# Root additions and shifts of the hyperbolic heads as one instruction per head, with the order of all stages and the places of the passes rewritten

## The chip, the cores and the metric

One Trainium2 chip, all 8 of its cores, each with one row of the batch; no data passes between cores. The metric is the device time in microseconds of the slowest core, with the median over runs. Engines are named as in the profile: PE (matmul), PEld (weight load), DVE (VectorE), ACT (ScalarE), POOL (GpSimd), SP (SyncE, which issues all DMAs here).

## The reference, cut to what matters

```python
x = x + _layernorm(_L0_attn_ref(_layernorm(x), qkv_w, proj_w, proj_b, curvature))
x = x + _layernorm(_L0_ffn_ref(_layernorm(x), W1, b1, W2, b2))   # W1, W2 ternary; relu; d_ff 512
...
# x: (8, 1024, 128), 16 heads of 8 channels, rotary, causal softmax over 1024 keys:
# heads 0-5 _sdpa(q, k, v, 1/sqrt(8)); heads 10-15 the same on normalized q, k with scale sqrt(8)
# heads 6-9:
def _hyp_attn(q, k, v, curv):
    tq = jnp.sqrt(1.0 / curv + jnp.sum(q * q, axis=-1, keepdims=True))
    tk = jnp.sqrt(1.0 / curv + jnp.sum(k * k, axis=-1, keepdims=True))
    inner = jnp.einsum('bhtd,bhsd->bhts', q, k) - tq * jnp.swapaxes(tk, -1, -2)
    arg = jnp.maximum(-curv * inner, 1.0 + 1e-07)
    dis = jnp.sqrt(1.0 / curv) * jnp.arccosh(arg)
    scores = 1.0 / (1e-06 + dis) + causal_bias
    return jnp.einsum('bhts,bhsd->bhtd', jax.nn.softmax(scores, axis=-1), v)
```

## The kernel before

**Tiling.** A core has 1024 tokens, in 8 blocks of 128 and two halves (chunks, c=0 and c=1) of 512 queries. The 16 heads stand in four groups of four: groups 0 and 1 are the plain heads (and two of the normalized), group 2 normalized heads, group 3 the four hyperbolic ones. Scores are computed transposed, keys on the partitions and queries along the row. A step k is one block of 128 keys against the queries of one chunk that may see it. Steps 0 to 3 belong to chunk 0 and have 512, 384, 256 and 128 queries per head; steps 4 to 7 are chunk 1 against the keys of chunk 0, 512 queries each; steps 8 to 11 are again the diagonal ones, 512, 384, 256, 128. With four heads a full step is a tile of 2048 elements per partition.

**Ordinary heads.** `fill` (line 631) computes scores of two or four heads into one of two PSUM tiles psS, ACT takes their exponential into Pt (`ordinary`, line 798), `pv` is the weighted sum on PE into psO (line 643). There are 36 positions: group 2 chunk 0, group 1 chunk 0, group 2 chunk 1 (positions 8 to 15), group 0 chunk 0 (16 to 19), group 1 chunk 1 (20 to 27), group 0 chunk 1 (28 to 35). For groups 0 and 1 the row maximum is taken first: `max` units (PE line 690 into one of two PSUM banks psM, DVE reduction line 1047), then `m_split` (lines 1094 to 1103, five small DVE operations that wait for each other, of which L1094, L1098 and L1103 read two tiles in SBUF), a transpose on PE and a copy `mts` (line 1108), and then SP writes one row set per head into QA by DMA (line 598). Position 20 waits for the maxima of `mts1` of chunk 1, position 28 for those of `mts0` of chunk 1, which are the last maxima of the kernel (`m_split0` of chunk 1).

**Hyperbolic heads.** Each step k runs through a chain on its tile Rt[k % 4]: `hs` (PE line 663, DVE clamp into Ut line 967), `hv` (DVE line 974, u(u+2), two inputs in SBUF), `h_ln` and `h_root` (ACT lines 803 and 807, the square root), **add_root** (line 460: Rt = Rt + Ut), `h_cosh` (ACT line 811, logarithm), **distance** (line 464: one instruction per head, since the factor rcv differs by head), `h_lnd` and `h_inv` (ACT lines 815 and 819), **shift** (line 471: Rt = Rt - mB, mB the row maxima of the same scores, made by `max_h`, `hm_*`, `mth`, `mb`), on diagonal steps a mask on POOL (line 1286), `h_exp` (ACT line 826) and `h_pv` (PE). The three passes in bold run on POOL unless the table CHOICE has a 1 at k, when they run on DVE.

**Order.** `ORDER` is one written list of all 454 stages, and every engine walks it from its start to its end and issues its own part of each stage, so the list fixes the order on each engine; a pass stands at the place of h_root, h_cosh or h_inv. The engines are tied to each other by semaphores alone. SP waits in order too (`held`), with the DMAs of `part`, `hterm`, `load`, `mts` and `c_out`.

**The end.** The closing stages (`yT`, `proj`, `c_mid`, `c_norm`, `cT`, `f1`, `f2`, `c_out`) run on four pieces of the tokens: piece 0 is chunk 0, pieces 1 to 3 are the parts of chunk 1, of 2, 1 and 1 blocks. Pieces 1 to 3 need the last weighted sums of group 0 and of the hyperbolic group.

Of the kernel before, what the change touches and what calls it, by code (L numbers as in the profile page):

```python
# [168 lines left out]


ORDER = """
a_stats*2 a_norm*2 fills xT qkv*4 n_power square xT n_root qkv*2 n_scale qkv*2 split*2 part*2 w_abs n_term square
n_term hterm w_tern n_power n_root load n_scale w_tot split*2 part hterm part hs*5 fill*2 hv hs max_h*5 hs h_ln max1*3
max_h*4 max1 hs h_root hs h_cosh hv h_ln max_h*2 hs hv h_root fill*2 max1 pv h_ln fill hm_u max1 hm_root hm_dist hs
hm_split h_root h_ln load hv m_split1 pv*2 h_cosh load h_lnd load h_cosh fill max_h mts1 max_h*2 hs*3 fill h_root fill
mth max0*2 h_lnd*2 h_cosh mb*2 h_inv fill hs fill pv mb*2 h_inv*2 oev max0*2 h_lnd fill*2 pv max_h h_inv max_h pv
max_h*3 h_exp hs fill ot max_h fill max0 pv*2 hs*2 h_exp max_h*2 fill hs fill oev h_pv hv pv fill hv fill h_pv h_ln
fill max_h h_root fill pv*2 ot max1 max0 h_ln max0*3 h_root max0*2 fill max0 fill max_h*2 pv h_exp max_h hs*3 h_exp
max_h*3 fill*2 hs m_split0 h_cosh*2 max1 h_pv*2 mts0 hv pv fill*2 pv hs*2 h_ln max_h*2 pv*2 hs*2 h_root max_h*3 h_lnd
max_h fill*2 oev max_h*2 h_lnd max_h max0 fill*2 max1*2 hm_root max1 pv hm_u h_cosh max1 hm_dist h_ln hv hm_split  # L180
h_root fill h_lnd max1 fill h_inv max1*3 pv mth hs*2 max1*4 m_split1 mb*2 h_cosh mts1 mb*2 pv h_inv hs h_lnd h_inv
oev_h ot fill*2 pv oev max0*2 fill max0 pv max0 fill max0*3 pv h_exp*2 ot_h max0 hs fill h_pv fill*2 hv hs*3 h_inv
h_exp fill max0 h_ln h_root h_exp max0*2 h_pv max0*7 fill hs max0 ot h_ln fill hv pv*2 max0*4 fill max0*2 h_root
m_split0 yT pv fill*2 mts0 proj h_cosh pv*2 h_cosh h_pv fill*2 pv fill*2 h_lnd fill oev c_mid fill pv hs*2 h_inv hs
fill*2 c_norm h_lnd hv pv cT fill h_pv ot f1 h_inv h_ln*2 hv f1 h_exp f1*2 h_root*2 pv*2 fill*2 h_cosh f2 h_exp fill*2
h_cosh h_pv pv h_pv pv h_lnd h_inv oev_h h_lnd oev fill*2 ot ot_h yT pv*2 h_inv oev h_exp*2 proj h_pv oev_h ot ot_h yT
oev c_mid h_pv oev_h ot ot_h c_norm proj yT cT proj c_mid*2 f1 c_norm*2 f1 f2 cT*2 c_out*2 f1*2 f2*2 c_out*2
"""
# [1150 lines left out]
```

## Time and profile before

| | |
|---|---|
| median of 3 runs | 261.61 us (260.92 to 264.75) |
| the profiled execution, its own time | 264.38 us |
| its span on its slowest core (core 4) | 262.6 us |
| spans of the 8 cores | 255.2 to 262.6 us |
| busy on core 4: PE, DVE, ACT, POOL | 178.7, 195.6, 180.7, 152.1 us |

All rows below are of core 4 unless a line names another. The profiled execution is 1.8 us longer than its span on that core, and 2.8 us longer than the median of the runs. A row of the timeline gives the start and the length of a group of instructions, the engine, the line, the tiles, the count, and in brackets the idle time of the engine just before and what ended it. In a row with a count the length is from the first start to the last end.

### The profile page before, as it was taken

The page shows a single profiled execution, that of the slowest core. Times are in us where ns is not written, and L with a number is a line of the kernel's source. Part 1 is how long each engine was busy: PE and PEld are TensorE (multiplying, and loading weights), DVE is VectorE, ACT ScalarE, POOL GpSimd, SP SyncE. Part 2 cuts the span into 40 slices and gives each one's busy share as a digit, 9 for nine tenths or more (in the row PEclk, how much of TensorE's full clock was granted, in tenths as well). Part 3 has the DMA queues.
Part 4 walks back from the last instruction along what each step waited for, and adds up shares of the span by engine and source line. Part 5 has one row for each costly group of instructions (what it writes and reads, how often), then busy time and mean ns, then how long its engine had stood idle before and what let it go on. Part 6 is the DMA issues. An engine that isn't in the chain of part 4 may idle for free.

```text
span 262.6 us, 3614 instructions; the slowest of 8 cores (255.2 to 262.6 us)
## 1 busy us (share of the span) xinstructions
PE 178.7 (68%) x1099; PEld 78.9 (30%) x1114; DVE 195.6 (74%) x435; ACT 180.7 (69%) x190; POOL 152.1 (58%) x133
## 2 busy tenths in 40 slices
...
GB/s 128 59 25 95 17 138 206 178 150 150 135 36 5 0 0 4 0 0 2 1 1 2 0 0 3 0 1 0 2 1 1 3 0 0 2 0 0 1 2 80
DMA packets 6356, 9.39 MB, mean 36 GB/s; under 512 B 886, under 2 KB 5342, under 8 KB 5762
## 3 DMA queue, kind: packets, MB, share of 16 engines
...
## 4 chain that ended last, share of the span: by engine, by line
PE 36%; DVE 30%; ACT 9%; DMA 9%; issue 7%; POOL 4%; SPq 4%; POOLq 0%; another core or an unknown queue 0%; DVEq 0%; ACTq 0%
DVE mx L1047 10%; PE psO L643 8%; PE psS L631 5%; DMA KA<-k_parts 5%; PE psM L690 5%; DVE Rt L974 4%; PE psM L746 3%; PE psM L618 3%; PE psM L671 3%; PE psM L737 2%; ACT Pt L798 2%; DMA x<-x 2%; PE psM L663 2%; PE psM L693 2%; DVE Ut L967 2%
## 5 line engine op out<-in xcount | busy, mean ns | idle before, releaser
L798 ACT ACTIVATE Pt<-psS 128x1024 f32<-128x1024 f32 (+2 forms) x60 | 53.8, 938 | 28.0 <-PE psS L634 21.2
L1047 DVE TENSOR_REDUCE mx<-psM 128x1 f32<-128x512 f32 (+3 forms) x96 | 59.0, 653 | 11.2 <-PE psM L693 6.6
L690 PE MATMUL psM<-KA,QA 128*128 128x512 bf16 (+3 forms) x111 | 37.3, 367 | 21.8 <-DVE mx L1047 12.1
L471 POOL TENSOR_TENSOR Rt<-Rt,mB 128x2048 f32<-128x2048 f32 (+3 forms) x11 | 39.3, 3580 | 16.3 <-ACT Rt L819 9.4
L631 PE MATMUL psS<-QA,KA 128*128 128x512 bf16 (+3 forms) x141 | 38.8, 358 | 2.1 <-ACT Pt L798 1.6
L460 POOL TENSOR_TENSOR Rt<-Rt,early 128x2048 f32<-128x2048 f32 (+1 forms) x5 | 20.4, 4087 | 25.7 <-ACT Rt L807 25.6
L464 POOL TENSOR_SCALAR Rt<-Rt,rcv 128x512 f32<-128x512 f32 (+3 forms) x36 | 23.0, 638 | 16.7 <-ACT Rt L811 14.4
L643 PE MATMUL psO<-Pt,V 128*32 128x512 f32 (+3 forms) x288 | 31.5, 531 | 0.3 <-ACT Pt L798 0.3
L690 PEld LDWEIGHTS psM<-KA,QA 128*128 128x128 bf16 x120 | 12.2, 105 | 49.2 <-DVE mx L1047 29.2
L663 PE MATMUL psM<-QA,KA 128*128 128x512 bf16 (+3 forms) x45 | 15.2, 390 | 15.4 <-DMA KA<-terms 8.7
L803 ACT ACTIVATE Rt<-Rt 128x2048 f32<-128x2048 f32 (+3 forms) x12 | 17.7, 1491 | 8.2 <-DVE Rt L974 8.2
L811 ACT ACTIVATE Rt<-Rt 128x2048 f32<-128x2048 f32 (+3 forms) x12 | 17.6, 1484 | 4.6 <-POOL Rt L460 4.6
L460 POOL TENSOR_TENSOR Rt<-Rt,Ut 128x512 f32<-128x512 f32 (+2 forms) x5 | 16.0, 3194 | 7.8 <-ACT Rt L807 7.6
L631 PEld LDWEIGHTS psS<-QA,KA 128*128 128x128 bf16 x144 | 14.0, 104 | 21.7 <-issue 12.3
L967 DVE TENSOR_SCALAR early<-psM 128x512 f32<-128x512 f32 x20 | 13.2, 687 | 9.0 <-remote 7.1
L634 PE MATMUL psS<-kb,identb 128*128 128x128 bf16 x96 | 19.3, 235 | 0.0
L826 ACT ACTIVATE Rt<-Rt 128x2048 f32<-128x2048 f32 (+3 forms) x12 | 17.7, 1489 | 1.4 <-POOL Rt L1286 1.3
L815 ACT ACTIVATE Rt<-Rt 128x2048 f32<-128x2048 f32 (+3 forms) x12 | 17.7, 1485 | 1.0 <-POOL Rt L464 0.8
L693 PE MATMUL psM<-kb,identb 128*128 128x128 bf16 x80 | 18.1, 250 | 0.3 <-issue 0.2
L819 ACT ACTIVATE Rt<-Rt 128x2048 f32<-128x2048 f32 (+3 forms) x12 | 17.8, 1493 | 0.0
L807 ACT ACTIVATE Rt<-Rt 128x2048 f32<-128x2048 f32 (+3 forms) x12 | 17.7, 1486 | 0.2
L1223 POOL TENSOR_TENSOR vare_c<-mv_c,epsln 128x1 f32<-128x1 f32 (+2 forms) x12 | 2.5, 210 | 21.6 <-DVE mv_c L946 21.6
...
## 6 DMA issues: line engine op xcount, KB each, us to landing
QA<-q_parts SPq DMA_DIRECT2D x12, 192.0 KB
KA<-k_parts SPq DMA_DIRECT2D x12, 192.0 KB
...
```

The lines of the kernel that those rows point to most:

```text
L460: engine.tensor_tensor(tile(k), tile(k), Ut[k % 2][:, :, 0:span(k)[1]], ALU.add).then_inc(pass_done_by, 1)
L464: last = engine.tensor_scalar(tile(k)[:, h, :], tile(k)[:, h, :], rcv[:, h:h + 1], EPS_HYP, ALU.mult, ALU.add)
L471: engine.tensor_tensor(tile(k), tile(k), mB[:, :, t0 - HALF * c:t0 - HALF * c + w], ALU.subtract).then_inc(sub_done[place("shift", k)], 1)
L631: last = nc.tensor.matmul(o, keys(slot, s), queries(slot, t0, w), start=True, stop=not diag, skip_group_check=True)
L634: last = nc.tensor.matmul(o[:, 0:P], identb, mask_kq, start=False, stop=True, skip_group_check=True)
L643: last = nc.tensor.matmul(psO[32 * h:32 * h + 32, int(g == HYP_GROUP), o:o + w], V[:, s, VW * (G * g + h):VW * (G * g + h) + 32], tile[:, ...
L663: last = nc.tensor.matmul(misc(u)[:, w * h:w * h + w], keys(slot, STEPS[k][1]), queries(slot, t0, w), start=True, stop=True, skip_group_ch ...
L690: last = nc.tensor.matmul(o, queries(s, P * tb, P), KA[:, kh, s, 0:kn], start=True, stop=not diag, skip_group_check=True)
L693: last = nc.tensor.matmul(o[:, kn - P:kn], identb, mask_qk, start=False, stop=True, skip_group_check=True)
L798: nc.scalar.activation(Pt[:, n % PR, hr[0]:hr[1], 0:w], scores_of(i, hr[1] - hr[0], w), ACT.Exp).then_inc(s_free[i % 2], 1)
L967: nc.vector.tensor_scalar(Ut[k % 2][:, h0:h0 + nh, 0:w], misc(u)[:, 0:nh * w].rearrange("p (h t) -> p h t", h=nh), -1.0, ARG_MIN, ALU.mult ...
L1047: nc.vector.tensor_reduce(mx[:, kh, i0:i0 + ns, tb], misc(u)[:, 0:ns * kn].rearrange("p (s k) -> p s k", s=ns), AX.X, ALU.max).then_inc(fr ...
```

## The change

It does four things. `add_root` and `shift` become four instructions, one per head, of 128 to 512 elements, and the semaphore is counted up by the last of them; `distance` stays as it was. The table CHOICE is rewritten: DVE now has add_root of steps 1, 10 and 11 (before 1 and 10), distance of steps 7, 8, 10 and 11 (before 7, 8, 9) and shift of steps 1, 6 and 10 (before 5). The list ORDER is rewritten as a whole, with the same stages. Nothing else is changed; the values computed are the same.

```diff
 CHOICE = {
-    "add_root": [0, 1, 0, 0, 0, 0, 0, 0, 0, 0, 1, 0],
-    "distance": [0, 0, 0, 0, 0, 0, 0, 1, 1, 1, 0, 0],
-    "shift": [0, 0, 0, 0, 0, 1, 0, 0, 0, 0, 0, 0],
+    "add_root": [0, 1, 0, 0, 0, 0, 0, 0, 0, 0, 1, 1],
+    "distance": [0, 0, 0, 0, 0, 0, 0, 1, 1, 0, 1, 1],
+    "shift": [0, 1, 0, 0, 0, 0, 1, 0, 0, 0, 1, 0],
 }
...
         def add_root(engine, k):
-            pass_done_by = w_ready[place("add_root", k)]
-            engine.tensor_tensor(tile(k), tile(k), Ut[k % 2][:, :, 0:span(k)[1]], ALU.add).then_inc(pass_done_by, 1)
+            for h in range(N_HYP):
+                own = tile(k)[:, h, :]
+                last = engine.tensor_tensor(own, own, Ut[k % 2][:, h, 0:span(k)[1]], ALU.add)
+            last.then_inc(w_ready[place("add_root", k)], 1)
...
-            engine.tensor_tensor(tile(k), tile(k), mB[:, :, t0 - HALF * c:t0 - HALF * c + w], ALU.subtract
-                                 ).then_inc(sub_done[place("shift", k)], 1)
+            for h in range(N_HYP):
+                own = tile(k)[:, h, :]
+                last = engine.tensor_tensor(own, own, mB[:, h, t0 - HALF * c:t0 - HALF * c + w], ALU.subtract)
+            last.then_inc(sub_done[place("shift", k)], 1)
```

Of ORDER, the stretch from the second maxima of the hyperbolic heads to the last fills (the word `h_exp*2` takes the next two steps of h_exp, and so on):

```diff
-max_h fill*2 oev max_h*2 h_lnd max_h max0 fill*2 max1*2 hm_root max1 pv hm_u h_cosh max1 hm_dist h_ln hv hm_split
-h_root fill h_lnd max1 fill h_inv max1*3 pv mth hs*2 max1*4 m_split1 mb*2 h_cosh mts1 mb*2 pv h_inv hs h_lnd h_inv
-oev_h ot fill*2 pv oev max0*2 fill max0 pv max0 fill max0*3 pv h_exp*2 ot_h max0 hs fill h_pv fill*2 hv hs*3 h_inv
-h_exp fill max0 h_ln h_root h_exp max0*2 h_pv max0*7 fill hs max0 ot h_ln fill hv pv*2 max0*4 fill max0*2 h_root
-m_split0 yT pv fill*2 mts0 proj h_cosh pv*2 h_cosh h_pv fill*2 pv fill*2 h_lnd fill oev c_mid fill pv hs*2 h_inv hs
+max_h*3 pv max1 fill oev h_lnd fill max1*4 fill max_h*3 h_pv hs*2 hm_u pv hm_root fill hm_dist pv hv ot hs h_cosh h_ln
+hm_split fill h_root max1*4 fill mth max1*3 h_lnd max1 pv*2 oev_h h_lnd mb hs*2 mb m_split1 hs h_cosh h_inv mts1 mb
+h_inv mb max0*2 oev hs max0 h_inv h_lnd fill*4 hs h_exp pv h_inv max0*2 fill ot ot_h hs max0 fill hs max0*2 h_pv
+h_exp*2 fill*2 pv hv h_ln h_pv h_root max0*4 h_pv max0*3 fill*2 pv*2 hv max0 h_ln max0*2 h_exp max0*2 fill max0*3
+h_root max0*2 h_pv m_split0 fill*2 pv mts0 yT h_cosh fill h_cosh pv*2 h_lnd proj fill pv oev c_mid fill h_lnd hs*2
...
```

Read off both lists, up to marks that the prediction uses:

| mark | what only one list has ahead of it |
|---|---|
| DVE, `mts1` of chunk 1 | after: shift 1, two more `hs` of step 8, one `oev`, one `ot` |
| DVE, `m_split0` of chunk 1 | before: shift 5; after: shift 1 and shift 6 |
| ACT, the fill of position 20 | nothing |
| ACT, the first fill of position 28 | after: `h_lnd` of step 8 |
| DVE, `proj` of piece 1 | before: shift 5, distance 9; after: shift 1, 6 and 10, add_root 11, distance 10 and 11 |

In PE's own order, the fill of position 27 stands behind `proj` of piece 0, two `pv` and one `h_pv` before the change, and directly behind the `yT` transposes after it. In SP's order only `hterm` of chunk 1 and the first `part` of chunk 1 change places. In the first 45 stages ACT takes `xT` of chunk 1 ahead of `square`, and DVE takes `w_abs` ahead of the first `split`.

## Rows read from the trace of the kernel before

**Rows 1.** The page, shares of the engines.
```profile
PE 178.7 (68%) x1099; PEld 78.9 (30%) x1114; DVE 195.6 (74%) x435; ACT 180.7 (69%) x190; POOL 152.1 (58%) x133
```
**Rows 2.** Three stretches: length, then busy us of PE, PEld, DVE, ACT, POOL.
```profile
48.00:196.00 148.00, 111.48 (x695) 43.16 (x712) 126.00 (x209) 117.19 (x105) 85.42 (x50) 0.84 0.09 27
196.00:241.00 45.00, 36.98 (x282) 16.68 (x277) 30.06 (x82) 37.19 (x39) 29.84 (x26) 0.96 0.00 1
241.00:262.60 21.60, 13.53 (x76) 10.44 (x76) 13.62 (x54) 5.34 (x17) 6.42 (x16) 0.84 0.09 25
```
**Rows 3.** Timeline of DVE, 187 to 201 us.
```profile
187.34 4.69 DVE L974 SCALAR_TENSOR_TENSOR Rt<-Ut 128x1536 f32<-128x1536 f32 x1
191.95 3.81 DVE L1047 TENSOR_REDUCE mx<-psM 128x1 f32<-128x512 f32 x6
...
196.71 3.41 DVE L1103 TENSOR_TENSOR msp<-mres,msp 128x16 bf16<-128x16 f32 x1
...
200.69 0.41 DVE L1108 COPY mT<-psM 12x512 bf16<-12x512 bf16 x1
```
**Rows 4.** Timeline of POOL over the same stretch.
```profile
185.87 4.54 POOL L460 TENSOR_TENSOR Rt<-Rt,early 128x2048 f32<-128x2048 f32 x1 [1.82 <-ACT Rt L807]
196.61 3.43 POOL L460 TENSOR_TENSOR Rt<-Rt,Ut 128x1536 f32<-128x1536 f32 x1 [6.20 <-ACT Rt L807]
```
**Rows 5.** Timeline of DVE on another core, core 6.
```profile
193.22 3.43 DVE L1098 SCALAR_TENSOR_TENSOR mres<-mm,msp 128x16 f32<-128x16 f32 x1
```
**Rows 6.** Timeline of ACT, 198 to 209, then 231 to 241 us.
```profile
206.19 3.59 ACT L798 ACTIVATE Pt<-psS 128x512 f32<-128x512 f32 x4 [3.84 <-PE psS L634]
...
234.66 0.63 ACT L815 ACTIVATE Rt<-Rt 128x512 f32<-128x512 f32 x1 [0.80 <-POOL Rt L464]
...
237.88 1.06 ACT L826 ACTIVATE Rt<-Rt 128x1024 f32<-128x1024 f32 x1 [0.40 <-POOL Rt L1286]
239.88 0.63 ACT L826 ACTIVATE Rt<-Rt 128x512 f32<-128x512 f32 x1 [0.95 <-POOL Rt L1286]
```
**Rows 7.** Timeline of DVE: add_root 1.
```profile
72.98 1.75 DVE L460 TENSOR_TENSOR Rt<-Rt,Ut 128x1536 f32<-128x1536 f32 x1
```
**Rows 8.** Timeline of DVE, 158 to 166 us: distance 7, shift 5.
```profile
158.28 1.67 DVE L464 TENSOR_SCALAR Rt<-Rt,rcv 128x512 f32<-128x512 f32 x4
161.76 2.29 DVE L471 TENSOR_TENSOR Rt<-Rt,mB 128x2048 f32<-128x2048 f32 x1
```
**Rows 9.** Groups of instructions by form: 512 elements on POOL and on DVE.
```profile
L471 POOL TENSOR_TENSOR Rt<-Rt,mB 128x512 f32<-128x512 f32 x2 | 2.6, 1276 | 0.0
...
L1172 DVE TENSOR_TENSOR x<-x,xn 128x512 f32<-128x512 f32 x1 | 0.7, 691 | 0.0
```
**Rows 10.** Timeline of ACT at position 20's fill.
```profile
164.22 1.94 ACT L798 ACTIVATE Pt<-psS 128x1024 f32<-128x1024 f32 x2 [0.52 <-PE psS L631]
```
**Rows 11.** Stretches around position 28's first fill, columns as in rows 2.
```profile
164.20:206.80 42.60, 30.99 (x207) 11.66 (x209) 37.75 (x65) 31.45 (x26) 23.77 (x7) 0.96 0.01 1
206.80:240.50 33.70, 28.72 (x217) 13.03 (x218) 20.00 (x57) 31.14 (x33) 23.60 (x24) 1.00 0.00 0
```
**Rows 12.** Timeline of POOL, 225 to 239 us.
```profile
225.49 2.23 POOL L460 TENSOR_TENSOR Rt<-Rt,Ut 128x512 f32<-128x512 f32 x1
228.28 2.14 POOL L464 TENSOR_SCALAR Rt<-Rt,rcv 128x256 f32<-128x256 f32 x4 [0.56 <-ACT Rt L811]
...
232.92 1.71 POOL L464 TENSOR_SCALAR Rt<-Rt,rcv 128x128 f32<-128x128 f32 x4
234.71 2.36 POOL L471 TENSOR_TENSOR Rt<-Rt,mB 128x1024 f32<-128x1024 f32 x1
```
**Rows 13.** Timeline of POOL: beside shift 5, beside distance 8 and 9, alone.
```profile
161.79 6.65 POOL L471 TENSOR_TENSOR Rt<-Rt,mB 128x2048 f32<-128x2048 f32 x1 [6.02 <-DVE mB L1087]
...
204.63 2.41 POOL L1225 TENSOR_TENSOR rstd_c<-vare_c,mhalf 128x4 f32<-128x4 f32 x1
...
211.52 1.01 POOL L1225 TENSOR_TENSOR rstd_c<-vare_c,mhalf 128x4 f32<-128x4 f32 x1
```

More of the change, by code:

```diff
@@ L171 @@
 ORDER = """
[L172 to L176, printed above, removed]
@@ L177 @@
-max_h*3 h_exp hs fill ot max_h fill max0 pv*2 hs*2 h_exp max_h*2 fill hs fill oev h_pv hv pv fill hv fill h_pv h_ln
-fill max_h h_root fill pv*2 ot max1 max0 h_ln max0*3 h_root max0*2 fill max0 fill max_h*2 pv h_exp max_h hs*3 h_exp
-max_h*3 fill*2 hs m_split0 h_cosh*2 max1 h_pv*2 mts0 hv pv fill*2 pv hs*2 h_ln max_h*2 pv*2 hs*2 h_root max_h*3 h_lnd
-max_h fill*2 oev max_h*2 h_lnd max_h max0 fill*2 max1*2 hm_root max1 pv hm_u h_cosh max1 hm_dist h_ln hv hm_split
-h_root fill h_lnd max1 fill h_inv max1*3 pv mth hs*2 max1*4 m_split1 mb*2 h_cosh mts1 mb*2 pv h_inv hs h_lnd h_inv
@@ L182 @@
-oev_h ot fill*2 pv oev max0*2 fill max0 pv max0 fill max0*3 pv h_exp*2 ot_h max0 hs fill h_pv fill*2 hv hs*3 h_inv
-h_exp fill max0 h_ln h_root h_exp max0*2 h_pv max0*7 fill hs max0 ot h_ln fill hv pv*2 max0*4 fill max0*2 h_root
-m_split0 yT pv fill*2 mts0 proj h_cosh pv*2 h_cosh h_pv fill*2 pv fill*2 h_lnd fill oev c_mid fill pv hs*2 h_inv hs
-fill*2 c_norm h_lnd hv pv cT fill h_pv ot f1 h_inv h_ln*2 hv f1 h_exp f1*2 h_root*2 pv*2 fill*2 h_cosh f2 h_exp fill*2
-h_cosh h_pv pv h_pv pv h_lnd h_inv oev_h h_lnd oev fill*2 ot ot_h yT pv*2 h_inv oev h_exp*2 proj h_pv oev_h ot ot_h yT
@@ L187 @@
-oev c_mid h_pv oev_h ot ot_h c_norm proj yT cT proj c_mid*2 f1 c_norm*2 f1 f2 cT*2 c_out*2 f1*2 f2*2 c_out*2
+xT a_stats*2 fills a_norm*2 qkv*4 n_power xT square n_root qkv*2 n_scale qkv*2 w_abs split*2 part n_term square part
+n_power n_scale hterm w_tot n_root load split*2 hterm part*2 hs*5 n_term hv fill*2 max_h w_tern max_h h_ln max_h*4
+load h_root max1 max0 load max1 hs max_h hs fill hs load max_h*3 hv max_h fill max1*2 h_ln hm_u hs h_root h_cosh max_h
+fill hm_root hs h_ln fill pv*2 hv h_root max1*2 hs m_split1 hm_dist h_cosh pv mts1 hv hm_split hs max_h*2 h_cosh h_ln
@@ new lines @@
+hs*2 h_lnd*2 h_root pv max1 fill*2 h_lnd mth fill oev mb h_cosh pv max0 mb*3 h_inv fill max_h*4 pv h_inv*2 h_lnd ot
+fill*2 h_exp*2 fill max_h pv max_h hs max0*2 hs*2 fill hs pv hs h_inv fill h_pv*2 fill h_exp oev hv*2 pv*2 h_ln max0
+h_root h_ln fill ot max0*4 fill max_h*2 h_root max_h*4 h_pv max_h fill hs*2 pv hs fill max0 fill max0 hs fill max0
+fill max0 h_exp pv m_split0 hv fill mts0 pv h_cosh pv fill max_h*2 h_cosh h_ln hs max_h*2 hs fill max_h h_root pv
+max_h*3 pv max1 fill oev h_lnd fill max1*4 fill max_h*3 h_pv hs*2 hm_u pv hm_root fill hm_dist pv hv ot hs h_cosh h_ln
```

4 lines of the change are left out of this document (added).

## The prediction

> **What bounds the kernel now.** The page comes first: no engine is full over the span, DVE is the busiest with 74% [rows 1]. A share over the whole span hides that the limit changes, so the windows by stage are next [rows 2]. From 48 to 196 us DVE is busy 126.0 of 148 us and ACT 117.2: DVE sets the pace. From 196 to 241 us ACT is busy 37.2 of 45 us and DVE only 30.1: ACT sets it. The last 21.6 us are the closing stages of the last three pieces, a serial chain in which nothing is half full.
>
> The chain of waits links these. The last row maxima of the ordinary heads are reduced by 195.8, then come the five small operations of `m_split0`, the copy of `mts0` at 200.7 [rows 3], its DMAs, and the first fill of position 28 at about 206.8, which is 0.6 us after the first ACT row at 206.19 [rows 6]. From there ACT has nearly unbroken work up to 240.5 us.
>
> Two rows of DVE in that chain are far too long. The `hv` of step 9, 1536 elements, takes 4.69 us [rows 3] where an add of the same size takes 1.75 [rows 7]: 2.9 us too much. It ends at 192.0, which is the end of POOL's add_root 8 at 190.4 [rows 4] plus its own 1.7. And an operation on 16 elements takes 3.41 us, beside POOL's add_root 9, and ends just behind it. On core 6 it is the operation two places earlier that takes 3.43 [rows 5]; all cores have one such. So a DVE instruction that reads two SBUF tiles waits for the end of the POOL instruction under way. The converse is there too: shift 4 on POOL takes 6.65 us instead of 4.5 beside DVE's shift 5 [rows 13].
>
> The Trainium skill, "SBUF — State Buffer", section "Who interferes with whom", says that the pair of ports shared by the two engines is locked for a whole instruction, and counts a DVE tensor_scalar in its fast mode among those that lock it. The trace agrees: the 4-element power on POOL takes 2.41 us beside DVE's distance 8 and 9 and 1.01 us alone [rows 13]. By this rule the distance passes that the change puts on DVE delay POOL too.
>
> **The change part by part.** The sum is made on the profiled execution, 264.38 us.
>
> *The splits.* On DVE, six instructions of 512 elements in a row take 3.81 us, the last 0.69 long, so 0.62 from start to start [rows 3]. Four take 2.5 us where one of 2048 lets the next start after about 2.2 [rows 8]: +0.3 for a full pass, +0.2 for a narrower one. On POOL 512 elements take 1.28 [rows 9], four of them 5.1 against 4.54 [rows 4]: +0.6. Eleven full passes stay on POOL, so some +6 us, but POOL is busy 85 of 148 us in the middle [rows 2] and ACT has other stages between a pass and its next step; I cost them at nothing there, and if that cover is gone it is +0.6 for each pass on the path.
>
> The row for 512 elements alone is 0.69 us [rows 9], and four of those would be 2.76 against 2.29 [rows 8]. The Trainium skill, "VectorE: DVE Perf Modes", section "The TRN2 errata — SBUF-src ops pay a fixed extra latency per instruction", speaks against such a split: every instruction pays the latency again. By it a full pass costs +0.47, and the sum below would be about 0.5 us worse. Where instructions follow without a wait, rows 3 show the lower price, and I take that.
>
> *DVE's work ahead of the last maxima.* The lists differ there by shift 1 (four of 384, 1.9 us: 1.75 less the overlap, plus 0.2), shift 6 for shift 5 (+0.3), and the split of add_root 1 (+0.2): **+2.4 us** on the engine that sets the pace. Bounds +2.0 to +3.5.
>
> *The two stalls.* `hv` 9 still meets add_root 8 in the new list (h_root 8 is 13 stages ahead of it), and `m_split0` still meets add_root 9. But it now waits for an instruction of 1.28 or about 1.0 us at most. For `hv` 9 I keep 1.0 of 2.9: **-1.9**. In `m_split0` three of the five operations read two tiles, so it may wait up to three times; I keep 1.0 of 3.2: **-2.2**. Bounds: both stalls whole (0), or both gone (-6.1). Together with the line above the copy of `mts0` comes 1.7 us earlier.
>
> *ACT up to position 28.* ACT idles 3.84 us before the fill of position 27 [rows 6], which on PE stands behind `proj`, two `pv` and an `h_pv`; in the new list PE does it first, and ACT gets `h_lnd` 8 as well (2048 elements, 1.8 us), whose distance pass on DVE now stands ahead of `proj`. But ahead of `mts1` of chunk 1 DVE gets 4.4 us more (shift 1 1.9, two `hs` 1.2, `oev` 0.6, `ot` 0.5, split 0.2). ACT had 0.52 us of idle there before the fill of position 20 [rows 10], and has the same work ahead of it in both lists; so this fill comes at 168.6 instead of 164.2. From 164.2 to 206.8 ACT is busy 31.4 of 42.6 us [rows 11]. The new list has 1.8 more in it, so position 28 is at 168.6 + 33.3 = 201.9 if ACT never idles. The maxima would allow it about 203.8 to 205.1. With a few of the 11.2 us of idle left over I take 205.9: **-0.9**. Bounds 203.8 and 213.
>
> *ACT behind position 28.* `h_lnd` 8 is gone from there: **-1.8**. ACT waits for POOL 0.80, 0.40 and 0.95 us near the end [rows 6], because POOL is a chain of add_root 11, distance 10 and 11 and shift 10, 2.23 + 2.14 + 1.71 + 2.36 = 8.4 us [rows 12]. All four go to DVE, where by the spacings above they are about 4 us, in a stretch where DVE is busy 20.0 of 33.7 [rows 11]; what is late next is DVE itself, behind `f1` and `f2` of piece 0. I take **-1.4** of 2.15. Bounds 0 and -2.2.
>
> *Head and tail.* Up to 48 us ACT's `xT` comes 0.7 us earlier and `w_abs`, 1.3 us, moves ahead of `split`; the two about cancel and the loads of 48 to 60 us follow the same SP order: 0, bounds -0.7 and +1. No added wait stands in SP's queue. The closing chain has the same operations in the same order on DVE: 0.
>
> Sum: -0.9 - 1.8 - 1.4 = **-4.1 us**, so 264.4 becomes 260.3. The median of the runs is 2.8 below the profiled execution; taken off it the forecast is 261.6 - 4.1 = **257.5 us**.
>
> **The rivals.**
>
> *A. The new order also takes out DVE's idle time.* In the middle DVE has 22 us of it and ACT 31 [rows 2]; For it: every stage is placed anew, and the fills of position 1 now stand between h_root 0 and h_cosh 0, where ACT had only POOL's pass to wait for. Against it: DVE's idle there is mostly waiting for loads and for PE's banks, which no list removes. If 5 of the 22 go and ACT follows, -9: **252.5 us**.
>
> *B. ACT takes over as the bound ahead of position 28 (slower).* Its fill of position 20 is 4.4 us late, and if the idle of 11.2 us, mostly waits for PE and for `hv`, comes back whole, position 28 is at 168.6 + 33.3 + 11.2 = 213.1 instead of 206.8: +6.3. With -1.8 and -1.4 behind it that is +3.1; with the POOL passes of add_root 8 and 9 each 0.6 later, +4.3: **265.9 us**. It decides from 7 us of idle on ACT between positions 20 and 28; at 3 to 6 my forecast holds. For it: the waits for PE are spread over the stretch. Against: the 3.84 and ACT's wait for `hv` 9 have causes that the change removes.
>
> *C. The splits don't do what they say.* If three waits in `m_split0` sum to the old one and `hv` 9, let in late each time, waits as long, DVE only has its +2.4, position 28 comes at 209.2, and -1.8 and -1.4 leave -0.8: **260.8 us**.
>
> **How the numbers follow.** The forecast's case has 0.50, with 254.5 to 260.5 of its own; A 0.17, C 0.18, B 0.15. A measurement of this kernel tells about 2% from no change, which is 256.4 and 266.8. Faster by over 2%: all of A and 0.35 of the forecast's case, 0.35. Slower by over 2%: somewhat under half of B, and a piece for what an order of 454 stages can hide, 0.10. Within: 0.55. For 8 in 10, half of A and most of B are left out, about 2 in 10: 252.5 to 264.5.
>
> **What would show it.** Right: `hv` 9 under 3 us and `m_split0` under 2.2 in total, no DVE instruction of two SBUF inputs stalled by more than 1.3; DVE busy about equal in the middle in spite of 2.4 more work; ACT idle of 4 us ahead of position 20's fill; ACT needing 30 to 31 us from the first fill of position 28 to its last `h_exp` (33.7 before); no wait for POOL over 0.5 us in ACT's last 15. Wrong: a DVE row still over 3 us beside POOL (C); ACT idle over 7 us between positions 20 and 28 (B); or position 20's fill no later than before, which would mean that DVE's idle gave way (A).

## The result, and the profile after

The changed kernel takes 270.67 us (median of 4 runs, 269.14 to 272.61) where the kernel before, beside it, takes 262.41 (4 runs, 260.92 to 264.75). The ratio is 1.031, with a 95% interval of 1.0196 to 1.0424: slower by about 8 us. The forecast was 257.5 us, in a range up to 264.5. The program has a faster and a slower state, and in what follows a median is over all runs of a kernel, while a ratio compares its fast runs alone with fast runs of the kernel before made beside them, so the two need not agree to the last tenth. The profiled execution took 271.8 us; its slowest core, core 7, spans 270.0, and all rows of after are of it.

The page's row of shares, against [rows 1]: DVE has 13.6 us more to do, the others about the same.

```profile
PE 183.4 (68%) x1114; PEld 81.0 (30%) x1114; DVE 209.2 (77%) x460; ACT 181.5 (67%) x190; POOL 151.1 (56%) x180
```

Three stretches, columns as in [rows 2], the cuts moved with the stages.

```profile
48.00:196.00 148.00, 115.01 (x702) 43.44 (x701) 130.30 (x214) 115.60 (x103) 89.01 (x90) 0.85 0.09 27
196.00:245.00 49.00, 37.08 (x273) 17.32 (x274) 36.66 (x91) 38.48 (x40) 23.07 (x30) 0.90 0.00 1
245.00:270.00 25.00, 14.86 (x90) 11.10 (x90) 15.90 (x64) 6.74 (x19) 8.31 (x20) 0.86 0.08 22
```

Some 5 us of them are the passes that DVE took over, at the lengths they have alone. The rest sits in few rows of the timeline of DVE: the first two are shift 1 and shift 6, then `hv` 9 (shorter than before, and still longer than alone), four of the five operations of `m_split0`, the copy of `mts0`, and the first operation of `c_norm` of piece 0 on each of the four blocks. The copy of `mts0` is there for its start alone.

```profile
96.52 4.55 DVE L476 TENSOR_TENSOR Rt<-Rt,mB 128x384 f32<-128x384 f32 x4
...
167.90 6.31 DVE L476 TENSOR_TENSOR Rt<-Rt,mB 128x512 f32<-128x512 f32 x4
...
189.77 2.83 DVE L979 SCALAR_TENSOR_TENSOR Rt<-Ut 128x1536 f32<-128x1536 f32 x1
...
198.82 0.95 DVE L1101 TENSOR_SCALAR msp<-mm 128x16 bf16<-128x16 f32 x1
199.81 0.91 DVE L1103 SCALAR_TENSOR_TENSOR mres<-mm,msp 128x16 f32<-128x16 f32 x1
200.75 0.93 DVE L1106 CAST msp<-mres 128x16 bf16<-128x16 f32 x1
201.72 0.94 DVE L1108 TENSOR_TENSOR msp<-mres,msp 128x16 bf16<-128x16 f32 x1
203.23 0.41 DVE L1113 COPY mT<-psM 12x512 bf16<-12x512 bf16 x1 [0.57 <-PE psM L623]
...
215.84 5.07 DVE L956 TENSOR_SCALAR xn<-x,mv_c,rstd_c 128x128 f32<-128x128 f32 x4 [0.23 <-POOL rstd_c L1230]
```

The timeline of POOL has a split pass beside each of them: shift 0, shift 4 and 5, add_root 8, add_root 9, shift 8.

```profile
94.14 5.60 POOL L476 TENSOR_TENSOR Rt<-Rt,mB 128x512 f32<-128x512 f32 x4 [0.88 <-DVE mB L1092]
...
164.91 11.67 POOL L476 TENSOR_TENSOR Rt<-Rt,mB 128x512 f32<-128x512 f32 x8 [6.47 <-DVE mB L1092]
...
189.71 6.46 POOL L462 TENSOR_TENSOR Rt<-Rt,early 128x512 f32<-128x512 f32 x4 [8.22 <-ACT Rt L812]
198.72 3.85 POOL L462 TENSOR_TENSOR Rt<-Rt,Ut 128x384 f32<-128x384 f32 x4 [2.55 <-ACT Rt L812]
...
215.90 4.93 POOL L476 TENSOR_TENSOR Rt<-Rt,mB 128x512 f32<-128x512 f32 x4
```

What each DVE instruction in such a row took is in the view of one line's instructions (ns min/median/max, first and last start). The pieces of shift 6, where one of POOL's pieces takes 1.27 us, the four of `c_norm`, and last the four of `c_norm` before:

```profile
L476 DVE TENSOR_TENSOR Rt<-Rt,mB x4: 1283/1752/1757, 167.9 to 172.5; 128x512 f32<-128x512 f32 x4
...
L956 DVE TENSOR_SCALAR xn<-x,mv_c,rstd_c x4: 1297/1298/1416, 215.8 to 219.6; 128x128 f32<-128x128 f32 x4
...
L951 DVE TENSOR_SCALAR xn<-x,mv_c,rstd_c x4: 341/344/345, 213.6 to 214.4; 128x128 f32<-128x128 f32 x4
```

Each of these instructions of DVE takes longer than alone (0.69 and 0.34 us), and most of them by about one piece of POOL. The timeline of ACT shows where the time comes out: position 20's fill, position 28's, the two waits that follow `c_norm`, and the last `h_exp`.

```profile
168.15 1.94 ACT L803 ACTIVATE Pt<-psS 128x1024 f32<-128x1024 f32 x2 [0.56 <-PE psS L636]
...
208.80 1.93 ACT L803 ACTIVATE Pt<-psS 128x1024 f32<-128x1024 f32 x2
...
222.08 1.06 ACT L808 ACTIVATE Rt<-Rt 128x1024 f32<-128x1024 f32 x1 [3.15 <-DVE Rt L979]
...
227.38 3.10 ACT L803 ACTIVATE Pt<-psS 128x1024 f32<-128x1024 f32 x3 [3.15 <-PE psS L636]
...
246.18 0.63 ACT L831 ACTIVATE Rt<-Rt 128x512 f32<-128x512 f32 x1 [0.42 <-POOL Rt L1291]
```

Position 28 is 2.0 us later than before (208.8 against 206.8), from there to the end of the last `h_exp` are 38.0 us against 33.7, and the rest takes 23.2 against 22.1: 2.0 + 4.3 + 1.1 = 7.4, the difference of the spans.

### The profile page after: what moved, and what is told of

Same layout as the page of the kernel before. It is cut to its first block, busy times and chain, and to the rows that moved or that the text cites. A ratio compares the mean times of both kernels' runs of the same rounds, so it can differ in the third digit from the quotient of the medians.

```text
span 270.0 us, 3702 instructions; the slowest of 8 cores (264.0 to 270.0 us)
## 1 busy us (share of the span) xinstructions
PE 183.4 (68%) x1114; PEld 81.0 (30%) x1114; DVE 209.2 (77%) x460; ACT 181.5 (67%) x190; POOL 151.1 (56%) x180
## 4 chain that ended last, share of the span: by engine, by line
DVE 37%; PE 29%; DMA 11%; SPq 7%; issue 6%; ACT 5%; POOL 4%; POOLq 0%; DVEq 0%; ACTq 0%
DVE mx L1052 14%; PE psO L648 7%; PE psS L636 4%; DMA KA<-k_parts 4%; DVE Rt L476 4%; DVE Rt L979 4%; PE psM L695 4%; PE psM L742 3%; DMA bp_sb<-bproj 3%; PE psM L623 3%; PE psM L751 3%; DVE xn L956 2%; DMA x<-x 2%; PE psM L668 2%; DVE early L972 2%
## 5 line engine op out<-in xcount | busy, mean ns | idle before, releaser
L803 ACT ACTIVATE Pt<-psS 128x1024 f32<-128x1024 f32 (+2 forms) x60 | 54.8, 936 | 38.1 <-PE psS L639 22.2
L1052 DVE TENSOR_REDUCE mx<-psM 128x1 f32<-128x512 f32 (+4 forms) x96 | 59.4, 653 | 8.4 <-PE psM L698 6.0
L695 PE MATMUL psM<-KA,QA 128*128 128x512 bf16 (+3 forms) x120 | 40.8, 369 | 21.0 <-DVE mx L1052 10.7
L476 POOL TENSOR_TENSOR Rt<-Rt,mB 128x512 f32<-128x512 f32 (+3 forms) x36 | 39.2, 1120 | 11.8 <-DVE mB L1092 7.3
L636 PE MATMUL psS<-QA,KA 128*128 128x512 bf16 (+3 forms) x144 | 40.8, 367 | 3.4 <-ACT Pt L803 2.2
L467 POOL TENSOR_SCALAR Rt<-Rt,rcv 128x512 f32<-128x512 f32 (+3 forms) x32 | 20.1, 627 | 30.4 <-ACT Rt L816 28.3
L462 POOL TENSOR_TENSOR Rt<-Rt,early 128x512 f32<-128x512 f32 (+1 forms) x20 | 24.5, 1257 | 19.6 <-ACT Rt L812 19.6
L668 PE MATMUL psM<-QA,KA 128*128 128x512 bf16 (+3 forms) x48 | 17.4, 407 | 14.3 <-issue 8.9
L636 PEld LDWEIGHTS psS<-QA,KA 128*128 128x128 bf16 x144 | 13.9, 104 | 22.1 <-issue 11.8
L462 POOL TENSOR_TENSOR Rt<-Rt,Ut 128x512 f32<-128x512 f32 (+2 forms) x16 | 15.4, 994 | 5.5 <-ACT Rt L812 5.5
```

Source lines behind the costliest of these rows:

```text
L462: last = engine.tensor_tensor(own, own, Ut[k % 2][:, h, 0:span(k)[1]], ALU.add)
L467: last = engine.tensor_scalar(tile(k)[:, h, :], tile(k)[:, h, :], rcv[:, h:h + 1], EPS_HYP, ALU.mult, ALU.add)
L476: last = engine.tensor_tensor(own, own, mB[:, h, t0 - HALF * c:t0 - HALF * c + w], ALU.subtract)
L636: last = nc.tensor.matmul(o, keys(slot, s), queries(slot, t0, w), start=True, stop=not diag, skip_group_check=True)
L668: last = nc.tensor.matmul(misc(u)[:, w * h:w * h + w], keys(slot, STEPS[k][1]), queries(slot, t0, w), start=True, stop=True, skip_group_ch ...
L695: last = nc.tensor.matmul(o, queries(s, P * tb, P), KA[:, kh, s, 0:kn], start=True, stop=not diag, skip_group_check=True)
```

## The experiments

The theory after this reading: while POOL works through a string of instructions that read SBUF, each DVE instruction that needs what POOL needs waits for one of them, then POOL gets its next in, and so on in turn. A split pass then makes one wait into one for each instruction on the other side. I call it the alternation theory (theory T below). The rival, O, is that the new order and places themselves cost the time.

**The splits alone, and the order alone.** `split_alone` is the kernel before with the two hunks of `add_root` and `shift` from the change. `whole_in_new` is the changed kernel with these two hunks taken back:

```diff
-            for h in range(N_HYP):
-                own = tile(k)[:, h, :]
-                last = engine.tensor_tensor(own, own, Ut[k % 2][:, h, 0:span(k)[1]], ALU.add)
+            engine.tensor_tensor(tile(k), tile(k), Ut[k % 2][:, :, 0:span(k)[1]], ALU.add).then_inc(pass_done_by, 1)
```

> The kernel before with add_root and shift split by head; order and places of the passes as before. Theory T (while POOL works through a split pass, every DVE instruction that touches the shared pair waits for one POOL instruction, so that a split turns one wait of DVE into one for each of its instructions): shift 5 on DVE beside shift 4 on POOL takes about 6.3 us instead of 2.3 as in the changed kernel, the five operations of m_split0 of chunk 1 together stay at 4 to 4.5 us, hv 9 falls from 4.7 to about 2.8; sum +4.0 + 0 - 1.9 and what the longer POOL passes cost: +1 to +4 us against before. Rival O (the loss comes from the new order and places, the splits are neutral or good): -3 to 0 us against before.

> The changed kernel with add_root and shift as whole instructions again; new order and places kept. Theory T: shift 6 and shift 1 on DVE lose their repeated waits (6.3 and 4.6 us there), m_split0 waits once for 3.4, and c_norm of piece 0 waits at most once but for a whole shift 8; 3 to 6 us faster than the changed kernel, about 264 to 267 where that has 270. Rival O: within 1.5 us of the changed kernel, the order alone is the loss.

Measured: `split_alone` 266.31 us, ratio 1.0217 (1.0152 to 1.0281); `whole_in_new` 275.46 us, ratio 1.0559 (1.0495 to 1.0623). Both lie above what was expected: the first by 4.6 us over the kernel before where +1 to +4 was written down, the second by 8 us and with the other sign: with whole passes the new order is worse still. Its timelines of DVE and POOL (core 6) at `c_norm` of piece 0 show why, and that no split is needed for it:

```profile
214.36 8.84 DVE L952 TENSOR_SCALAR xn<-x,mv_c,rstd_c 128x128 f32<-128x128 f32 x4 [0.24 <-POOL rstd_c L1226]
```

```profile
214.40 4.50 POOL L472 TENSOR_TENSOR Rt<-Rt,mB 128x2048 f32<-128x2048 f32 x1
...
219.71 3.42 POOL L472 TENSOR_TENSOR Rt<-Rt,mB 128x1536 f32<-128x1536 f32 x1
```

The row of DVE is four instructions that take 0.34 us alone. Windows of the one line show them:

```profile
L952 DVE TENSOR_SCALAR xn<-x,mv_c,rstd_c x1: 4621/4621/4621, 214.4 to 214.4; 128x128 f32<-128x128 f32 x1
...
L952 DVE TENSOR_SCALAR xn<-x,mv_c,rstd_c x2: 654/2060/3467, 219.2 to 219.7; 128x128 f32<-128x128 f32 x2
```

The first takes 4.62 us, up to the end of shift 8, and the last 3.47, up to the end of shift 9; the two between, 0.33 and 0.65 us, fall where POOL has no pass. It is the same turn-taking, with long instructions on POOL's side.

**Which engine's passes are split.** In the next three, `place(...) == "pool"` (or `"vector"`) decides whether a pass is split.

```diff
-            for h in range(N_HYP):
-                own = tile(k)[:, h, :]
-                last = engine.tensor_tensor(own, own, Ut[k % 2][:, h, 0:span(k)[1]], ALU.add)
+            late = Ut[k % 2][:, :, 0:span(k)[1]]
+            if place("add_root", k) == "pool":
+                for h in range(N_HYP):
+                    own = tile(k)[:, h, :]
+                    last = engine.tensor_tensor(own, own, late[:, h, :], ALU.add)
+            else:
+                last = engine.tensor_tensor(tile(k), tile(k), late, ALU.add)
```

> The changed kernel with only the passes on POOL split; the six passes on DVE are whole instructions. Theory T: shift 6 waits once, about 3.6 us instead of 6.3, shift 1 about 2.7 instead of 4.6, m_split0 and c_norm of piece 0 as in the changed kernel (4.4 and 5.1): 2 to 4 us faster than the changed kernel. Rival O: no difference over 1 us.

> The changed kernel with only the passes on DVE split; those on POOL are whole. Theory T: the first of shift 6's four instructions may wait up to 4.5 us for a whole shift on POOL, and more if POOL gets in between again, so shift 6 takes 3 to 11 us; c_norm of piece 0 waits once, up to 4.5 us, or goes first; m_split0 waits once for 3.4. Near the changed kernel, -2 to +3 us. Rival O: no difference over 1 us.

> The kernel before with only the passes on POOL split; add_root 1 and 10 and shift 5 on DVE are whole. Theory T: what the split of DVE's passes costs in the old order is shift 5's 5.7 us beside shift 4 instead of 2.3 and add_root 10's 2.9 instead of 1.7; so this one is 2 to 4 us faster than the kernel with both split, which is 4.6 over the kernel before: +0.5 to +2.5 us against before. If the split on POOL is itself the loss (longer passes on the path): +4 us.

| order | POOL's passes | DVE's passes | median us | ratio to before (95%) |
|---|---|---|---|---|
| old | split | whole | 260.70 | 0.9851 (0.978 to 0.9922) |
| old | split | split | 266.31 | 1.0217 (1.0152 to 1.0281) |
| new | whole | whole | 275.46 | 1.0559 (1.0495 to 1.0623) |
| new | split | whole | 265.94 | 1.0189 (1.0092 to 1.0286) |
| new | whole | split | 281.16 | 1.0775 (1.0687 to 1.0863) |
| new (the change) | split | split | 270.67 | 1.031 (1.0196 to 1.0424) |

Two of the three expectations were wrong by more than a few tenths. `new_dve_split` was to lie within -2 to +3 us of the changed kernel and is 10.5 above it, with shift 6 at 8.21 us, `hv` 9 at 6.10 and `c_norm` of piece 0 at 8.86. `old_pool_split` was to be 0.5 to 2.5 us slower than the kernel before and is 1.5% faster. `new_pool_split` is 4.7 us faster than the changed kernel, where 2 to 4 was expected.

The two halves of the split have opposite signs. On POOL it gains in either order (0.9851 against 1; 1.0189 against 1.0559): a DVE instruction that comes alone waits for a quarter of a pass, `hv` 9 in the old order 2.66 us instead of 4.69, with no split on DVE. On DVE it loses in either order (1.0217 against 0.9851; 1.031 against 1.0189; 1.0775 against 1.0559), though by instruction counts it should cost 0.3 us for a pass. For the middle pair the intervals overlap, but the runs don't: 269.14 to 272.61 us against 264.28 to 267.84.

The rival is not refuted by this: the new order and places lose in each pair with the same splits, 1.0559 against 1, 1.0189 against 0.9851, and 1.031 against 1.0217, where the intervals overlap. So the change is made of +5.6% by order and places with whole passes, -3.7 by POOL's split and +1.2 by DVE's, in points of the ratio. How much of the first is the waits that the new order lets in, the holds below show.

Where the split on DVE costs in the new order is in the windows of `new_pool_split` (core 6), from position 20's fill to position 28's and from there to the end of the last `h_exp`:

```profile
167.52:204.57 37.05, 29.55 (x208) 10.86 (x207) 32.21 (x53) 32.93 (x26) 26.99 (x21) 1.00 0.00 1
204.57:242.79 38.22, 29.26 (x201) 13.53 (x199) 25.89 (x62) 29.91 (x33) 19.38 (x24) 0.87 0.00 1
```

The changed kernel has 40.65 and 38.00 there: 3.6 us of the loss by DVE's split lie ahead of position 28, where shift 6 takes 2.88 us whole and 6.31 split, and nothing behind it.

**One pass.** `old_dve_shift5` splits nothing but shift 5, on DVE (`if k == 5` in place of the test above); every other pass is whole.

> The kernel before with one pass split: shift 5 on DVE as four instructions of 512 elements; every pass on POOL stays whole. Alternation theory: each of the four waits for a POOL instruction if POOL has one ready. With shift 4 whole on POOL beside it the first piece is in at once or waits for the end of shift 4 (4.5 us), and what POOL has queued behind it gets in between the pieces: the pass takes 5 to 9 us instead of 2.3, and the kernel loses 3 to 6 us: 265 to 269, ratio 1.01 to 1.025. As split_alone was +4.6 and the split of POOL's passes alone gave -4, most or all of split_alone's loss is then in this one pass. Rival (splitting costs by the number of instructions, 0.3 us a pass): shift 5 takes 2.6 us and the time is unchanged, ratio 0.998 to 1.003; the loss of split_alone would then need both sides to be split.

Measured: 273.86 us, ratio 1.0416 (1.0295 to 1.0536), more than the expected 265 to 269. The timelines of DVE and POOL (core 6), and the pieces one by one (windows of one line's instructions):

```profile
162.05 11.12 DVE L481 TENSOR_TENSOR Rt<-Rt,mB 128x512 f32<-128x512 f32 x4
```

```profile
162.08 9.94 POOL L483 TENSOR_TENSOR Rt<-Rt,mB 128x2048 f32<-128x2048 f32 x2 [6.03 <-DVE mB L1099]
```

```profile
L481 DVE TENSOR_TENSOR Rt<-Rt,mB x1: 692/692/692, 162.0 to 162.0; 128x512 f32<-128x512 f32 x1
...
L481 DVE TENSOR_TENSOR Rt<-Rt,mB x2: 4975/4993/5011, 162.7 to 167.6; 128x512 f32<-128x512 f32 x2
```

The first piece took 0.69 us. The second and the third took 5.0 each, about one whole pass of POOL (4.5 us) plus what is left of their own; the fourth, 0.68, had nothing beside it. Whole, shift 5 is 2.29 us and it is POOL that waits, for 6.65 [rows 8, 13]. So 8.8 us on DVE, from one pass cut in four, and the kernel is 11 us slower (0.0416 × 262.4). Why it is 2 us more than the pass lost I did not trace.

**Holding POOL back.** If the waits are what costs, a semaphore that lets POOL start its pass only behind the DVE instruction takes them away with no change of the work. (The `nop` behind each wait is how this kernel writes such waits elsewhere too.) The holds stand in POOL's branch of h_root (`add_root`) or h_inv (`shift`):

```diff
                     e.wait_ge(r_ready, u[1] + 1)
+                    if u[1] == 9:
+                        e.wait_ge(msp_ready[0], 2)
+                        e.nop(nofuse=True)
+                    if u[1] == 8:
+                        e.wait_ge(v2_ready, 10)
+                        e.nop(nofuse=True)
                     add_root(nc.gpsimd, u[1])
```

`new_hold8` is the changed kernel with shift 8 held behind `c_norm` (`ln_out["c0"]` at 8). `new_ps_hold` is `new_pool_split` with this and add_root 9 held behind `m_split0`. `old_hold` is the kernel before, whole passes, with the two holds shown; `old_hold9` and `old_hold8` have one of them; `old_pool_hold` has both, and POOL's passes split.

> The changed kernel with one wait added: POOL starts shift 8 only when DVE has done c_norm of piece 0 (four instructions of 128 elements, 5.1 us beside shift 8 in the changed kernel, 1.1 alone). Theory T: c_norm takes 1.1 us, PE gets cT 4 us earlier, ACT's two waits of 3.15 us behind it shrink to about 1 together, shift 8 comes 1.2 later where ACT has other work: 3 to 4.5 us faster than the changed kernel, about 266.5. Rival O (order alone, the alternation hides beside other waits): less than 1 us.

> The changed kernel with only POOL's passes split, and two waits added on POOL: shift 8 behind c_norm of piece 0, add_root 9 behind m_split0 of chunk 1. Theory T: takes 4 us (c_norm) and 2 to 3 us (m_split0: 3.3 of waits gone, add_root 9 itself 3 to 4 later with ACT in need of it soon) off the 265.9 of the same kernel without the holds: 259 to 262, no slower than the kernel before. Rival O: 264 or more.

> The kernel before, whole passes, with two waits added on POOL: add_root 8 only behind hv 9 of DVE, add_root 9 only behind m_split0 of chunk 1. Theory T: hv 9 falls from 4.7 to 1.7 us and m_split0's waits of 3.2 go; the copy of mts0 comes 5 to 6 us earlier, add_root 8 3 us and add_root 9 up to 1 us later, and from there ACT is the bound, so 2 to 4 us of it reach the end: 257.5 to 260. If ACT is the bound ahead of position 28 already (my rival B), 0 to 1 us.

> The kernel before, and POOL starts add_root 9 only when DVE has issued the first two results of m_split0 of chunk 0. Before, one of the five small DVE operations there took 3.4 us beside add_root 9, while the hv of step 9 is left beside add_root 8 as it was. Alternation theory: the five operations of m_split0 take 0.2 to 0.4 us each, 1.6 to 2 in all instead of 4.6 to 5; the copy of mts0 comes some 3 us earlier, hv 9 stays at 4.4 to 4.7 us. Both holds together gave -5.9 us; if the two waits are worth what they last (3.2 and 2.9 us), this one alone gives -3: 258 to 261, ratio about 0.988. Rival (only the wait of hv 9 counted, as m_split0 would have been caught by ACT): no change, ratio 0.997 to 1.003. Rival (it was m_split0 alone): 255.8, ratio 0.978, as with both.

> The kernel before, and POOL starts add_root 8 only when DVE has issued hv 9. The hold of add_root 9 alone gave 0.3% (interval holds no change): in its trace the copy of mts0 then waits 0.9 to 2.1 us for PE, and ACT still waits 2.58 us for hv 9. Theory H (the wait that counts is the one of hv 9, because ACT runs into it and everything on ACT behind it shifts): hv 9 takes 1.75 us, ACT has no wait in front of its first step of step 9, and the kernel gains 3 to 6 us: 256.5 to 259.5, ratio 0.978 to 0.988, though m_split0 may still be stalled for 3.4 us. Rival J (either wait alone hides behind the other, only both together count): ratio 0.992 to 1.0, as for the hold of add_root 9.

> The kernel before with POOL's passes split in four, DVE's whole, and both holds (add_root 8 behind hv 9, add_root 9 behind the first results of m_split0). The split gave -4.0 us alone and the holds -5.9 alone. Alternation theory: both take away the same two waits (hv 9: 4.4 to 2.7 by the split, to 1.75 by the hold; m_split0: 3.4 to 0.98 by the split, to 0.4 by the hold), so they don't add: with the holds in place only +0.6 us for each POOL pass on the path is left of the split, and what other waits it shortens (shift 4 beside shift 5): 254 to 258, ratio 0.972 to 0.985, hv 9 1.8, m_split0 without a wait. Rival (the split gains by something else, such as shorter holds on ACT's or PE's way all over the middle): the gains add, 251 to 253, ratio 0.96. The run is also the old order beside the new one with the same passes (new order, POOL split, holds: 261.4): what is between them is the order, by the theory 3 to 7 us.

| kernel | median us | ratio to before (95%) |
|---|---|---|
| new_hold8 | 268.36 | 1.0200 (1.0115 to 1.0286) |
| new_ps_hold | 261.39 | 0.9950 (0.9915 to 0.9984) |
| old_hold | 255.80 | 0.9776 (0.9714 to 0.9839) |
| old_hold9 | 262.05 | 0.9965 (0.9915 to 1.0015) |
| old_hold8 | 259.38 | 0.9876 (0.9784 to 0.9968) |
| old_pool_hold | 259.29 | 0.9855 (0.9782 to 0.9928) |

Of the six forecasts two held: `new_ps_hold` (259 to 262) and `old_hold8` (0.978 to 0.988 by theory H). `new_hold8` gained 2.3 us where 3 to 4.5 was expected, `old_hold` is better than its 257.5 to 260, `old_hold9` gained next to nothing where 258 to 261 was expected, and `old_pool_hold` is above its 254 to 258.

*In the new order.* `new_hold8` gained less than expected: `c_norm` is at 1.11 us, but shift 8, now later, is followed by shift 9, and DVE's add_root 10 runs into that (timeline of DVE, core 6; 1.42 in the changed kernel):

```profile
226.04 4.54 DVE L462 TENSOR_TENSOR Rt<-Rt,early 128x256 f32<-128x256 f32 x4
```

`new_ps_hold`, where DVE's passes are whole, has no such row, and takes 9.1 us off the changed kernel's span (260.9 against 270.0, both core 7). The windows put it in two places. Position 20's fill is where it was (168.07 against 168.15); to position 28 it is 35.8 us instead of 40.65, and from there to the last `h_exp` 33.9 instead of 38.0; the rest is 23.1 in both.

```profile
168.15:208.80 40.65, 31.98 (x208) 11.94 (x207) 35.59 (x56) 33.14 (x26) 25.11 (x21) 0.92 0.00 1
208.80:246.80 38.00, 29.13 (x201) 13.47 (x199) 26.56 (x71) 29.91 (x33) 18.60 (x24) 0.87 0.00 1
```

```profile
168.07:203.84 35.77, 30.33 (x213) 11.32 (x211) 29.07 (x52) 32.81 (x26) 26.99 (x21) 0.99 0.00 1
...
203.84:237.77 33.93, 28.94 (x197) 13.22 (x195) 22.98 (x65) 29.81 (x33) 20.63 (x24) 0.90 0.00 1
```

The first fence is the changed kernel, the second `new_ps_hold`; ACT is the fourth engine. Its work is the same to 0.3 us, its idle time falls from 7.5 to 3.0 and from 8.1 to 4.1 us. With the windows of `new_pool_split` (37.05 and 38.22) between the two, the first stretch is 3.6 us shorter by DVE's whole passes and 1.3 more by the hold for `m_split0`, the second 4.3 shorter by the hold for `c_norm`. So some 9 us of the changed kernel's 270 come from waits between DVE and POOL, of which at most 1.5 can be the plain price of more instructions, 0.3 for each of five or six DVE passes.

*In the old order.* `old_hold` is 2.2% faster than the kernel before, and so faster than the changed one by more. Its timelines of DVE and POOL (core 2):

```profile
186.89 1.75 DVE L974 SCALAR_TENSOR_TENSOR Rt<-Ut 128x1536 f32<-128x1536 f32 x1
...
194.06 0.23 DVE L1103 TENSOR_TENSOR msp<-mres,msp 128x16 bf16<-128x16 f32 x1
195.60 0.41 DVE L1108 COPY mT<-psM 12x512 bf16<-12x512 bf16 x1 [0.75 <-PE psM L618]
```

```profile
188.77 4.53 POOL L460 TENSOR_TENSOR Rt<-Rt,early 128x2048 f32<-128x2048 f32 x1 [5.17 <-DVE Rt L974]
...
194.42 3.46 POOL L460 TENSOR_TENSOR Rt<-Rt,Ut 128x1536 f32<-128x1536 f32 x1 [1.13 <-DVE msp L1103]
```

Both rows of [rows 3] that were far too long are at their own length, and POOL starts its two passes only behind them ([rows 4] has add_root 8 inside `hv` 9); the slowest core spans 256.3 us instead of 262.6.

The hold of add_root 9 alone takes its wait away and gives 0.35%, with an interval that holds no change; the hold of add_root 8 alone gives 1.2%; both give 2.2%. That is more than the sum of the two, 1.6%, but by less than the intervals are wide, so it isn't shown that they help each other. In `old_hold9` ACT still waits for `hv` 9, and 2.45 us for PE behind it (timeline of ACT, core 3):

```profile
192.05 1.48 ACT L803 ACTIVATE Rt<-Rt 128x1536 f32<-128x1536 f32 x1 [2.58 <-DVE Rt L974]
...
199.51 1.72 ACT L798 ACTIVATE Pt<-psS 128x768 f32<-128x768 f32 x2 [2.45 <-PE psS L634]
```

In `old_hold8` it doesn't, but the wait in `m_split0` is still there, now in the cast of 16 elements (timeline of DVE, core 6), and ACT waits behind it for the fill of position 27 (timeline of ACT):

```profile
191.82 3.33 DVE L1101 CAST msp<-mres 128x16 bf16<-128x16 f32 x1
```

```profile
201.45 3.59 ACT L798 ACTIVATE Pt<-psS 128x512 f32<-128x512 f32 x4 [3.94 <-PE psS L634]
```

With both holds ACT's wait there, at its next fill, is one of 0.72 (timeline of ACT, core 2 of `old_hold`):

```profile
200.73 2.85 ACT L798 ACTIVATE Pt<-psS 128x1024 f32<-128x1024 f32 x3 [0.72 <-PE psS L631]
```

So behind an early `hv` 9 the wait in `m_split0` does reach ACT, for some 3 us. Theory H was right on the sign, and on the size at the edge of its range.

`old_pool_hold` against `old_hold` may show the other side of the split: once nobody waits for POOL's passes, cutting them seems to cost time, 0.9855 against 0.9776, but the intervals overlap. On seven of its eight cores the part behind the last `h_exp` takes 23.6 to 23.8 us, where `old_hold` has 21.7 to 22.2 on all; why was not looked for.

## Why the prediction was wrong

**What held.** `hv` 9 waits for a quarter of add_root 8: forecast -1.9, measured 4.69 to 2.83. Position 20's fill was forecast at 168.6 and is at 168.15, but the number held and not its sum, which was luck: up to this fill DVE is busy 132.1 us where it was busy 123.7, so 8.4 more in place of 4.4, and its idle time fell from 40.5 to 36.0, which the forecast had left alone and rival A had named (windows up to the fill, before and after; DVE is the third engine).

```profile
0.00:164.22 164.22, 105.45 (x600) 43.76 (x611) 123.74 (x260) 112.76 (x115) 98.08 (x88) 0.79 0.20 53
...
0.00:168.15 168.15, 108.75 (x630) 45.12 (x631) 132.14 (x276) 113.14 (x116) 100.11 (x119) 0.82 0.20 52
```

The waits of ACT for POOL near its end, 2.15 us in [rows 6], are one of 0.42; forecast -1.4.

**The steps that failed** are two. The larger is the collision of `c_norm` of piece 0 with shift 8, which stands at nothing in "ACT behind position 28"; it is told under that name below. The first in order is the price of a split pass on DVE: "0.62 from start to start", +0.3 for a full pass. It was read from six reductions out of PSUM that had nobody beside them [rows 3]. With POOL at work the distance is 1.75 us, and shift 6 is 6.31 us where 2.5 was in the sum, shift 1 4.55 where 1.9 was. The term "+2.4 on the engine that sets the pace", with bounds to +3.5, was +8.9. Shift 1's part had cover (position 20's fill is in the same place in `new_ps_hold`, where shift 1 takes 2.06); shift 6's had none. What such a pass costs was on the page of before, in the other direction: shift 4 on POOL at 6.65 beside shift 5 [rows 13] says that the two meet, and in pieces each of DVE's waits in its turn. `old_dve_shift5` shows it on a single pass, and the table has the same sign in each of its three pairs.

**m_split0.** The forecast let three of five operations wait, 2.2 us saved. Four waited: besides L1103 and L1108 also a tensor_scalar and a cast of 16 elements with one input, 0.95 and 0.93 us instead of 0.20. The Trainium skill, "SBUF — State Buffer", section "Who interferes with whom", lists tensor_scalar and cast among those that can take the shared pair, in their fast mode, and the rows of after agree. I had used that list for the distance passes and not for the small ones, nor for `c_norm`. From 198.62 to 202.66 the five take 4.0 us, where they took 4.3: next to nothing was saved. Rival C had this half right, and its mark, a DVE row over 3 us beside POOL, is there three times, in shift 1, shift 6 and `c_norm`, though not where it was looked for.

**ACT up to position 28.** Forecast 205.9; 208.8. The rival B named the mark, 7 us of ACT idle between the positions, and 7.5 are there; but its cause was wrong. Not waits for PE that come back: `new_ps_hold` has 3.0 of idle in the same order, and its position 28 is at 203.84, ahead of the 205.9 forecast. The waits of shift 6 and `m_split0` are the difference, 3.6 and 1.3 us by the windows above.

**ACT behind position 28.** Forecast -3.2; measured +4.3. Of the 7.5 us between, about 4 are a collision that I had not looked for: `c_norm` of piece 0, 1.11 us before, and ended ahead of shift 8, now meets it. Before, `c_norm` had 0.7 us in hand (timelines of DVE and POOL of the kernel before):

```profile
213.60 1.11 DVE L951 TENSOR_SCALAR xn<-x,mv_c,rstd_c 128x128 f32<-128x128 f32 x4
...
215.37 4.89 POOL L471 TENSOR_TENSOR Rt<-Rt,mB 128x2048 f32<-128x2048 f32 x1 [2.84 <-ACT Rt L819]
```

Now it comes 2.2 us later and shift 8 only 0.5, so the two start within 0.06 us. That `h_lnd` 8 at its earlier place, the move that I counted at -1.8, is what brought shift 8 forward against `c_norm` is read off the lists and was not tried. `c_norm` takes 5.07 us, and PE, then ACT wait behind it:

```profile
221.06 1.09 PE L623 MATMUL psM<-kc,xn 128*128 128x128 f32 x4 [5.12 <-DVE xn L956]
```

The rest is the order: even in `new_ps_hold` the stretch is 33.9, not 30.5. ACT has 1.3 us less to do there than before (29.8 against the 31.1 of [rows 11]) and idles 1.6 more, in part 2.3 us for a fill that PE does behind `f1` of piece 0, as PE's timeline of `new_ps_hold` shows:

```profile
215.02 2.85 PE L750 MATMUL psM<-xT,w_sb 128*128 128x512 f32 x4
217.70 1.03 PE L644 MATMUL psS<-QA,KA 128*128 128x512 bf16 x4
```

**The closing chain.** Forecast 0, measured +1.1 in the changed kernel and +1.0 in `new_ps_hold`; on all cores it is 22.0 to 22.3 us before and 23.2 to 23.4 after. The forecast's premise, the same order on DVE, doesn't hold: in the timelines `c_mid` of piece 1 starts at 240.99, ahead of the last copy `oev` (242.83), and now at 248.62, behind it (248.41), so the last `ot` waits for it. What that costs was not tried.

**The sum.** Order and places with nearly all of these waits gone (shift 6 is still at 2.87 us) are worth at most -1.7 us (260.9 against 262.6 on the spans; a ratio of 0.9950), where I had -4.1 with half of the waits still in; the waits add 9. `new_ps_hold` (0.9950, 0.9915 to 0.9984) against `old_pool_hold` (0.9855, 0.9782 to 0.9928) gives no sign that the new order is better by itself: POOL's passes are split in both, each has two holds, of which the one for `m_split0` is common to both, and `hv` 9 and `c_norm` are at their own length in both. The expectation had put 3 to 7 us between them; it is about 2.
